# Positions and tables between the next group's transposes, inverse roots by Ln and Exp, weights split during the experts

## The diff under test

PE no longer does `positions` and `table` ahead of the transposes: in the step of group g it does `table` of g - 1 after the first logits of g + 1, and `positions` of g after the second. ACT does the root of g + 1 first, then `front` of g + 1, then `put_ids` and `sums` of g. The inverse root becomes exp(-0.5 ln v), with one table set loaded at the start, and the reciprocal on DVE goes. The attention weights are loaded whole in the middle of the first stage and split by ACT (scaling and rounding) and DVE (the rest) between the expert bodies; POOL has no part in it. The fourth expert's weights are loaded with the first three.

```diff
@@ -290,7 +292,7 @@
             def load_expert(e, b):
                 sp.dma_start(wexp[:, b, :, :], we[bass.ds(e, 1), :, :].rearrange("e (p k) f -> p (e k) f", k=KT)).then_inc(wexp_in[b], 16)
 
-            for b in range(EB - 1):
+            for b in range(EB):
                 load_expert(b, b)
 
             def norm_body(i):
@@ -305,10 +307,14 @@
 
                             load_x(n + 2 * TB, h, j)
 
-            repeated(sp, NG, norm_body)
-
-            sp.wait_ge(weights_split, KT + 1)
-            load_expert(EB - 1, EB - 1)
+            norm_body(0)
+            with sp.Fori(1, NG // 2) as i:
+                norm_body(i)
+            sp.dma_start(raw_qkv[:, :, :], wqkv.rearrange("(p k) n -> p k n", k=KT)).then_inc(raw_in, 16)
+            sp.dma_start(raw_wo[:, :, :], wo.rearrange("(k p) n -> p k n", p=P)).then_inc(raw_wo_in, 16)
+            with sp.Fori(NG // 2, NG - 1) as i:
+                norm_body(i)
+            norm_body(NG - 1)
 
             def expert_loads(i):
                 for b in range(EB):
...
@@ -448,11 +427,6 @@
                 wait(pool, pos_done, k * 2)
                 gp.tensor_tensor(before[:, 1 - h, :, :], before[:, h, :, :], group_sum[:, :, :], ALU.add).then_inc(before_step, 1)
 
-            def split_and_load(c):
-                split_raw(c)
-                if c + 2 <= KT:
-                    load_raw(c + 2)
-
             norm_tiles(0, 0)
 
             def norm_body(i):
@@ -462,12 +436,7 @@
                     count_group(i, h)
 
 
-            for c in range(KT + 1):
-                norm_body(c)
-                split_and_load(c)
-            with pool.Fori(KT + 1, NG - 1) as i:
-                norm_body(i)
-            norm_body(NG - 1)
+            repeated(pool, NG, norm_body)
 
 
             for j in range(TB):
@@ -624,13 +593,14 @@
                     ins = mm(logit_ps[h][:, j * E:(j + 1) * E], xT1[:, j % 2, k, :], wgate[:, k, :], start=(k == 0), stop=(k == KT - 1))
                 ins.then_inc(logits_done, 1)
 
-            def front(i, h):
+            def front(i, h, between=lambda j: None):
                 i, h = group_in_body(i, h)
                 g = i * 2 + h
                 transposes(g, 0)
                 for j in range(1, TB):
                     transposes(g, j)
                     logits(g, h, j - 1)
+                    between(j)
                 logits(g, h, TB - 1)
 
             def positions(i, h):
@@ -663,14 +633,21 @@
 
             def norm_body(i):
                 for h in range(2):
-                    if not (is_first(i) and h == 0):
-                        positions(*group_back(i, h))
-                        table(*group_back(i, h))
-                    if not (is_last(i, NG) and h == 1):
-                        front(i, h + 1)
+                    last, first = is_last(i, NG) and h == 1, is_first(i) and h == 0
+
+                    def between(j):
+                        if j == 1 and not first:
+                            table(*group_back(i, h))
+                        if j == 2:
+                            positions(i, h)
+
+                    if last:
+                        between(1)
+                        between(2)
+                    else:
+                        front(i, h + 1, between)
 
             repeated(pe, NG, norm_body)
-            positions(NG - 1, 1)
             pe.wait_ge(before_step, NB * 3)
             pe.wait_ge(pos_read, NB * 2 - 1)
             mm(count_ps[:, 0:E], ones[:, :], before[:, 0, 0, :], start=True, stop=True)
@@ -845,6 +822,7 @@
         @block.scalar
         def _(act):
             sc = nc.scalar
+            sc.preload_act_table_set("natural_log_exp_and_others")
 
             def norms(g, h, j):
 
@@ -863,7 +841,11 @@
 
             def root_of(g):
                 wait(act, root_wanted, g + 1)
-                sc.activation(root[:, :, :], ve[:, :, :], ACT.Sqrt).then_inc(root_made, 1)
+                sc.activation(log_ve[:, :, :], ve[:, :, :], ACT.Ln).then_inc(log_made, 1)
+                wait(act, log_made, g + 1)
+
+                wait(act, xpx_made, g * TB)
+                sc.activation(inv[:, :, :], log_ve[:, :, :], ACT.Exp, scale=-0.5).then_inc(root_made, 1)
 
             def front(i, h):
                 i, h = group_in_body(i, h)
@@ -905,19 +887,13 @@
 
             def norm_body(i):
                 for h in range(2):
-                    g = i * 2 + h
-                    if not (is_first(i) and h == 0):
-                        put_ids(*group_back(i, h))
                     if not (is_last(i, NG) and h == 1):
-                        root_of(g + 1)
-                    if not (is_first(i) and h == 0):
-                        sums(*group_back(i, h))
-                    if not (is_last(i, NG) and h == 1):
+                        root_of(i * 2 + h + 1)
                         front(i, h + 1)
+                    put_ids(i, h)
+                    sums(i, h)
 
             repeated(act, NG, norm_body)
-            put_ids(NG - 1, 1)
-            sums(NG - 1, 1)
             act.wait_ge(gate_made, 1)
             sc.activation(gb[:, :], ga[:, :], ACT.Exp).then_inc(gate_exp, 1)
 
@@ -931,7 +907,28 @@
                     wait(act, y_copied, n + 1)
                     act.dma_start(yb_rows[bass.ds(n * P, P), :], ysb[:, b, :]).then_inc(ysb_out[b], 16)
 
-            repeated(act, NE, expert_body)
+            def round_weights(c):
+
+                if c < KT:
+                    raw, hi = raw_qkv[:, c, :], wqkv_hi[:, c, :]
+                    if c == 0:
+                        act.wait_ge(raw_in, 16)
+                        act.wait_ge(gvec_scaled, 1)
+                    sc.activation(raw[:, 0:D], raw[:, 0:D], ACT.Identity, scale=gvec_q[:, c:c + 1]).then_inc(raw_scaled, 1)
+                    sc.activation(raw[:, D:3 * D], raw[:, D:3 * D], ACT.Identity, scale=gvec[:, c:c + 1]).then_inc(raw_scaled, 1)
+                    act.wait_ge(raw_scaled, 2 * c + 2)
+                else:
+                    raw, hi = raw_wo[:, :, :], wo_hi[:, :, :]
+                    act.wait_ge(raw_wo_in, 16)
+                sc.activation(hi, raw, ACT.Copy).then_inc(raw_rounded, 1)
+
+            expert_body(0)
+            for c in range(KT + 1):
+                expert_body(c + 1)
+                round_weights(c)
+            with act.Fori(KT + 2, NE - 1) as i:
+                expert_body(i)
+            expert_body(NE - 1)
 
 
             experts_done(act)
@@ -1018,7 +1015,7 @@
         @block.vector
         def _(dve):
             ve_ = nc.vector
-            STATS, ROUTE = 15, 6
+            STATS, ROUTE = 14, 6
 
             def spread(i, h, chain):
 
@@ -1035,12 +1032,9 @@
 
             def factors(g, chain):
 
-                wait(dve, root_made, g + 1)
-
                 wait(dve, xa_made, g * TB)
                 wait(dve, xpx_made, g * TB)
-                chain.did(ve_.reciprocal(inv[:, :, :], root[:, :, :]))
-                chain.settle()
+                wait(dve, root_made, g + 1)
                 chain.did(ve_.scalar_tensor_tensor(tmp8[:, :, :], inv[:, :, :], -0.5, inv[:, :, :], ALU.mult, ALU.mult))
                 chain.settle()
                 chain.did(ve_.tensor_tensor(tmp8[:, :, :], tmp8[:, :, :], ve[:, :, :], ALU.mult))
@@ -1100,6 +1094,8 @@
                 wait(dve, placed, g * 2 + 2)
 
             dve.wait_ge(const_made, CONSTS + SHAPED + B)
+            dve.wait_ge(gvec_in, 16)
+            ve_.tensor_scalar(gvec_q[:, :], gvec[:, :], SCALE, None, ALU.mult).then_inc(gvec_scaled, 1)
             first = Chain(dve, stat_step, 0)
             spread(0, 0, first)
             factors(0, first)
@@ -1155,8 +1151,21 @@
                 for j in range(TB):
                     second_base(i, j)
 
+            def take_off_rounded(c):
+
+                wait(dve, raw_rounded, c + 1)
+                if c < KT:
+                    raw, hi, lo = raw_qkv[:, c, :], wqkv_hi[:, c, :], wqkv_lo[:, c, :]
+                else:
+                    raw, hi, lo = raw_wo[:, :, :], wo_hi[:, :, :], wo_lo[:, :, :]
+                ve_.tensor_tensor(lo, raw, hi.bitcast(F32), ALU.subtract).then_inc(weights_split, 1)
+
             early_expert_body(0)
-            with dve.Fori(1, NB) as i:
+            early_expert_body(1)
+            for c in range(KT + 1):
+                early_expert_body(c + 2)
+                take_off_rounded(c)
+            with dve.Fori(KT + 3, NB) as i:
                 early_expert_body(i)
 
             dve.wait_ge(z_made, NT)
```

More of the change, by code:

```diff
@@ L135, in telephone_moe @@
         gvec = early_sb("gvec", [P, KT])
+        gvec_q = early_sb("gvec_q", [P, KT])
+        raw_qkv = early_sb("raw_qkv", [P, KT, 3 * D])
+        raw_wo = early_sb("raw_wo", [P, KT, D])
         wgate = early_sb("wgate", [P, KT, E])
@@ L143, in telephone_moe @@
         ve = early_sb("ve", [P, 2, TB])
-        root = early_sb("root", [P, 2, TB])
+        log_ve = early_sb("log_ve", [P, 2, TB])
         inv = early_sb("inv", [P, 2, TB])
@@ L180, in telephone_moe @@
```

(7 more changed lines are left out.)

## The program it belongs to

```python
xn = layernorm(x)                                   # eps 1e-5
a  = xn * rsqrt(mean(xn * xn) + 1e-6) * g           # attention: RMS norm, then
q, k, v = split(a @ Wqkv)                           # 16 heads of 32, blocks of 128 tokens,
h  = softmax(mask(q @ k_ext.T / sqrt(32))) @ v_ext  # keys of the block before and of this one
attn = xn + h @ Wo
logits = xn @ wg                                    # experts: the best two of 128
e1, e2 = top2(logits);  g1, g2 = their softmax gates / (g1 + g2)
loc1 = cumsum(one_hot(e1)) at e1 - 1                # place in the expert's list
loc2 = cumsum(one_hot(e2)) at e2 + counts1[e2] - 1
buf[e * 128 + min(loc, 127)] += xn where loc < 128
yb = einsum('ecd,edf->ecf', buf, we)
out = x + attn + g1 * v1 * yb[idx1] + g2 * v2 * yb[idx2]
```

## Where the time went without the edit

| | us |
|---|---|
| median of three runs (lowest, highest) | 2052.28 (2050.48, 2052.72) |
| the profiled execution, its span | 2051.44, 2049.7 |
| PE, DVE, ACT, POOL busy over the span | 1908.7, 1252.8, 976.4, 1137.6 |
| logits of the first and the last group copied (start) | 20.2, 266.1 |
| PE, DVE, ACT, POOL busy in the 80 us from 120 to 200 | 52.16, 64.57, 57.16, 50.52 |
| mean granted clock of TensorE in those 80 us | 0.74 of full speed |
| the same for PE in the 100 us from 400 to 500 (experts) | 100.00 busy, clock 1.00 |

### Profiler output for the unedited kernel

How to read it: one execution, slowest core, us unless ns; L and a number is a source line. 1 busy time by engine, 2 the same in 40 slices (tenths; PEclk the granted TensorE clock), 3 DMA queues, 4 the chain that set the end, 5 groups by cost and what they waited for, 6 DMA issues and landing times.

```text
span 2049.7 us, 46100 instructions
## 1 busy us (share of the span) xinstructions
PE 1908.7 (93%) x14613; PEld 1379.1 (67%) x14628; DVE 1252.8 (61%) x2462; ACT 976.4 (48%) x3133; POOL 1137.6 (56%) x1265
## 2 busy tenths in 40 slices
PE   5666679999999998899999999999999999999997
PEld 5555545555455555677777777777787787787774
DVE  6887632222311111777787777787777777777775
ACT  5677731111111111555555555655555555555554
POOL 5665332222222230676766766666766767766765
PEclk8787779999999999999999999999999999999998
DMA  8655459999999994121221222212112212212211
GB/s 323 212 208 184 164 185 397 407 402 400 389 403 407 400 398 169 58 68 58 82 67 61 77 67 71 72 61 86 57 61 87 63 54 87 67 56 82 67 50 39
DMA packets 113307, 340.59 MB, mean 166 GB/s; under 512 B 14064, under 2 KB 14064, under 8 KB 96880
## 3 DMA queue, kind: packets, MB, share of 16 engines
q1 hardware_dynamic: 73504, 235.18, 30.6%
q0 software_dynamic: 21328, 71.32, 10.8%
q10 hardware_dynamic: 18432, 33.56, 4.3%
HBM read 256.12 MB, written 83.89 MB: 166 GB/s over the span
## 4 chain that ended last, share of the span: by engine, by line
PE 41%; POOL 26%; issue 25%; ACT 4%; DVE 2%; POOLq 1%; DMA 1%; ACTq 0%; DVEq 0%; SPq 0%
PE score_ps L697 21%; POOL probs L499 13%; PE bank L719 6%; POOL y L525 5%; PE score_ps L624 4%; POOL v_change L510 3%; PE score_ps L688 3%; POOL pT_prev L504 2%; PE score_ps L615 2%; PE bank L799 1%; PE bank L789 1%; PE score_ps L767 1%; POOLq L39 1%; POOL slot_now L523 1%; ACT mask_id L890 1%
## 5 line engine op out<-in xcount | busy, mean ns | idle before, releaser
L982 ACT ACTIVATE probs<-merged,nmx 128x128 f32<-128x128 f32 x1024 | 399.2, 391 | 162.2 <-DVE nmx L1240 159.0
L697 PE MATMUL score_ps<-wexp,xT 128*128 128x512 f32 x1024 | 461.5, 594 | 1.5 <-DVE xT L1151 1.5
L504 POOL TENSOR_TENSOR pT_prev<-pT_all,keep_prev 128x512 f32<-128x512 f32 x256 | 300.1, 1172 | 267.7 <-ACT pT_all L961 267.6
L499 POOL TENSOR_TENSOR probs<-probs,rsum 128x512 f32<-128x512 f32 x256 | 316.7, 1237 | 34.5 <-DVE rsum L1249 34.5
L1151 DVE COPY xT<-score_ps 128x512 f32<-128x512 f32 x128 | 88.4, 691 | 391.1 <-PE score_ps L688 390.9
L697 PEld LDWEIGHTS score_ps<-wexp,xT 128*128 128x128 f32 x1024 | 186.8, 192 | 186.4 <-issue 186.4
L719 PE MATMUL bank<-xT_hi,wqkv_hi 128*128 128x256 f32 x1024 | 298.6, 292 | 1.5 <-DVE xT_lo L1209 1.5
L961 ACT ACTIVATE pT_all<-bank 128x512 f32<-128x512 f32 x256 | 153.2, 598 | 304.4 <-PE bank L799 303.9
L719 PE MATMUL bank<-xT_lo,wqkv_hi 128*128 128x256 f32 x1024 | 287.8, 281 | 0.0
L719 PE MATMUL bank<-xT_hi,wqkv_lo 128*128 128x256 f32 x1024 | 287.3, 281 | 0.0
L930 ACT ACTIVATE x<-score_ps 128x512 f32<-128x512 f32 x128 | 76.4, 597 | 433.4 <-PE score_ps L697 433.4
(11 more groups left out here) (164 smaller groups left out, 3378.4 us busy)
## 6 DMA issues: line engine op xcount, KB each, us to landing
wexp<-in_L_ffn_we SPq DMA_DIRECT2D x128, 1024.0 KB, 8.1
yb_rows<-x ACTq DMA_DIRECT2D x128, 256.0 KB, 8.0
x<-in_L_attn_x SPq DMA_DIRECT2D x64, 256.0 KB, 4.3
xa_rows<-xa SPq DMA_DIRECT2D x64, 256.0 KB, 4.1
xpx_rows<-xp SPq DMA_DIRECT2D x64, 256.0 KB, 4.1
xa<-xa_rows SPq DMA_DIRECT2D x32, 512.0 KB, 4.9
acc<-xpx_rows SPq DMA_DIRECT2D x64, 256.0 KB, 4.6
out<-acc SPq DMA_DIRECT2D x64, 256.0 KB, 2.3
```

The lines of the kernel that those rows point to most:

```text
L499: gp.tensor_tensor(part, part, rsum[:, s % 2, :].unsqueeze(2).to_broadcast([P, 4, P]), ALU.mult).then_inc(probs_scaled, 1)
L504: gp.tensor_tensor(pT_prev[:, s % 2, :], pT_all[:, s % 2, :], keep_prev[:, :], ALU.mult).then_inc(pT_made, 1)
L697: ins = mm(y_ps[b % 2][:, :], rowsT[:, b % 2, k, :], wexp[:, b, k, :], start=(k == 0), stop=(k == KT - 1))
L982: ins = sc.activation(probs[:, s % 2, hh * P:(hh + 1) * P], merged[:, s % 2, hh * P:(hh + 1) * P], ACT.Exp, bias=nmx[:, s % 2, hh:hh + 1], ...
```

## On the chip

About level: a run takes 0.34% more time than it did.

| | before | after |
|---|---|---|
| median of 13 runs each, us (lowest, highest) | 2052.2 (2048.08, 2053.75) | 2058.13 (2056.59, 2065.2) |
| ratio after / before | | 1.0034, 95% interval 1.0026 to 1.0042 |
| span of the profiled execution, us | 2049.7 | 2056.5 |
| first logits copied, us | 20.15 | 24.23 |
| last logits (group 16) copied, us | 266.07 | 275.87 |

The forecast was 2074 us, 22 more than before, with a range from 2053 to 2089; measured were 5.9 us more. Between the two traces the 6.8 us of span come about like this: +4.1 us until the first logits, +5.7 us in the 15 periods that follow (from the first to the last logits: 245.92 before, 251.64 after), -3.1 us from the last logits to the experts, +0.1 us in the experts, in which the weights are now split, and nothing more in attention.

A forecast was written before the change was run, and what follows sets the result against it. A group was taken as a loop of PE's stretch and ACT's gap: 2.6 - 0.9 = 1.7 us more, 26 us over 15 groups, 4 us back at the ends, 0 to 2 for the split; 2074 us, range 2053 to 2089.

The forecast's parts named there:

- positions and table in the stretch: PE, before the last logits of each group: moved matmuls lengthen an already dense stretch by about 2.6 us a group.
- table loads, roots and ACT's order: ACT's gap between logits and next transposes: shrinks from 8.0 to about 7.1 us, 0.9 us a group.
- weights split elsewhere: Split moved from POOL to ACT and DVE during the experts: lands in their slack, costing 0 to 2 us.
- what bounds a group: First stage: PE's transposes and logits, some 7.3 us, then ACT alone for 8.0 us, nothing beside them.
- The strongest rival: First transposes and logits: denser PE keeps its clock up, gives back 1.8 us a group, 2047 us; chance of faster 0.11.
- the second step: ACT's inverse root in the gap: Ln needs a further step, adding about 0.3 us a group.
- DVE's factors: After the root in the gap: no longer hidden under table load and sums, adding about 1.4 us a group.
- the split of the weights was off the path on POOL: POOL in the first stage: its splitting held up nothing, so taking it away gains nothing.
- both ends of the stage: Ends of the first stage: 4 us come back, from place no longer holding up rank and two loads going.
- the split in the experts is free: Experts: splitting by ACT and DVE lands in their slack, 0 to 2 us.
- the two loads of the forecast: Ends of the first stage: two table loads go, part of the 4 us that come back.

## Looking back

### Why the prediction had the right side and the wrong size

**The main cause.** The slowdown comes from the matmuls of positions and table, which PE used to do in a gap where it waited for ACT anyway and now does inside the stretch of transposes and logits that every group waits for. With only these put back the changed kernel took 2022.35 instead of 2058.13 us; the stretch fell from 10.4 to 7.4 us and the period from a mean of 16.8 to 14.2. The rest of the change is a gain, and nearly hides this: by the runs, the order costs +35.8 us, the wait for g at the start +4.2 (2058.13 against 2053.95), the weights loaded and split elsewhere give -7.3 (2044.05 against 2051.34 for the kernel before), and what remains, Ln and Exp of one table with ACT's new order, -25.9. This last figure is worked out: 2022.35 less the 4.2 of the wait is 2018.2, which is the kernel with all but the order and the wait, against 2044.05 with the split alone. The four therefore sum to +6.8 by construction (2058.13 less 2051.34); side by side +5.9 was measured. The shares hold for this way of taking the change apart: put into the kernel before by itself, the same order cost 24.9 us (2076.29 us) and not 35.8.

| term, us | forecast | by the runs |
|---|---|---|
| positions and table in the stretch, 15 groups, less what the ends give back | 39 - 4 = 35 | 35.8 |
| table loads, roots and ACT's order | -13.5 | -25.9 |
| weights split elsewhere | 0 to 2 | -7.3 |
| wait for g at the start | none | +4.2 |
| sum | 22 | 6.8 |

**Which steps failed.** Two: the gain of the roots was taken at about half its size, and the split of the weights was taken to be off the path. The first made 12.4 us of the miss, the second 7 to 9; the wait for g, which the forecast had not seen, hid 4.2 of them. That the time rose at all is partly luck: without that wait the changed kernel took 2053.95 us, a ratio to the kernel before of 1.0008 with an interval from 0.9998 to 1.0018, which is not clear of no change.

**Right: what bounds a group.** The prediction took a group as a loop of two pieces, PE's stretch and then ACT's gap, with the moved matmuls lengthening the first. Both traces show that, and 2.6 us a group was forecast for the stretch where the run with the order put back shows periods 2.6 us shorter (3.0 us in the one stretch compared).

**Right: the clock does not pay for it.** The strongest rival was that a denser PE would keep its clock up and do the first transposes and logits in half the time. In the changed kernel the first eight transposes of a group take 1.98 us and the first eight of its logits' matmuls 1.99, against 0.47 for four transposes and 0.89 for eight logits' matmuls further on; in the kernel before, the transposes took 1.98 us as well, and the logits' matmuls 1.62 to 2.06 in the groups read. The granted clock over these two was 0.50, the lower of its levels, and PE had stood idle for 6.6 us just before. The mean granted clock, idle time included, from 200 to 260 us was 0.81 after and 0.77 before.

**Mis-sized: what Ln and Exp and ACT's order give.** Forecast 0.9 us a group; measured 1.6 (periods of 15.8 us with the split alone moved, 14.2 with roots and ACT's order changed as well and PE's order old). The gap fell from 8.0 to 6.6 us in the changed kernel (6.5 with PE's order old), not to 7.1. The two table loads of 1.28 us were right. The forecast added 0.3 us for the second step and 1.4 for DVE's factors, 1.7 in all, and left the root itself, 0.21 us, standing; the changed kernel has 1.52 us from the start of Ln (228.97) to the normalised rows (230.49), with the root inside. That explains about 0.4 of the 0.7 us a group (15 times 0.7 makes 11 us). ACT's timelines give another 0.1, before and then after:

```profile
234.05 1.70 ACT L890 ACTIVATE mask_id<-mask,token_id 128x256 fp32r<-128x256 bf16 x4
...
238.58 0.49 ACT L900 ACTIVATE junk_z<-logit_now,nmax,ir 128x128 f32<-128x128 f32 x1
```

```profile
225.47 1.69 ACT L872 ACTIVATE mask_id<-mask,token_id 128x256 fp32r<-128x256 bf16 x4
227.06 0.48 ACT L882 ACTIVATE junk_z<-logit_now,nmax,ir 128x128 f32<-128x128 f32 x1
...
228.97 0.20 ACT L844 ACTIVATE log_ve<-ve 128x8 f32<-128x8 f32 x1
```

From the start of the ids to the start of the sums it was 4.53 us and is 1.59: 2.94 less, where two loads and the root are 2.77. Without a load between them the sums begin 0.1 us before the ids end. Less 2.94 and 1.52 more is the 1.4 us by which the gap of this group fell; the last 0.2 us of the 1.6 a group stay open. By the Trainium skill, page "ScalarE: Activation LUTs", section "What ACT_TABLE_LOAD costs", a switch of table sets costs a drain of some 1.4 us beside the load of 1.28. The trace does not bear that out here: ACT's root began 0.01 us after its load and the next load 0.02 us after the root.

**Wrong: "the split of the weights was off the path on POOL".** It was on it. DVE operations stood still until POOL's long ones were done (2.79 us for one that takes 0.17, 3.91 for one that takes 0.69), and the factors that every group waits for came late. With loading and splitting moved alone, the kernel took 7.3 us less and its 15 periods 9.0 us less, and the longest such operation fell from 3.91 to 0.69 us. Of the 9.0 us, 2.5 lie in the first period, before POOL splits anything, where its early loads of the weights are the likelier cause; no run separates loads and splitting. The Trainium skill, page "SBUF — State Buffer", section "Who interferes with whom", says that a DVE instruction with two SBUF inputs contends with a GpSimd instruction that reads SBUF, and that this contention is an exclusive lock. The trace agrees: the reciprocal, with one input, ran its 0.20 us while POOL was busy, and the next operation, with two, ended 0.02 us after POOL's. One operation with a single input, a TENSOR_SCALAR of 128x4, was held too (3.38 us instead of 0.17); the same section names `tensor_scalar` among those that can use both port pairs, and no run here shows which mode it was in. The forecast looked at one group near the end of the stage, where periods are 15.4 to 16.3 us; while POOL split they alternated between 16.3 and 18.0, and a list of all periods would have raised the question.

**Missed: the wait for g at the start.** The diff puts a wait for a load, and one small scaling, ahead of DVE's first statistics. g is the tenth load in SP's queue, behind eight of x and the gate's weights, and landed at 10.5 us, where DVE had begun at 6.1. The forecast gave both ends of the stage together -4 us. In the traces the far end gave -3.1 us, near what was foreseen, and the start took +4.1; moving the two lines gave 4.2 us back. The far end's gain is the order's: from the last logits to the end of the kernel it is 1780.6 us in the changed kernel, 1784.4 with PE's order put back and 1783.6 in the kernel before, so no other part of the change gave anything there, the two loads of the forecast included.

**Right: the split in the experts is free.** From the second expert's transposes to attention the kernel took 509.5 us before and 509.6 after.

### What to carry to other kernels

Work that fills an engine's wait cost nothing there; moved among the instructions that the wait leads to, it cost its whole time here, however well it seems to interleave. Before moving it, ask on which engine the chain stands at both places. And read the period of every turn of a loop, not of a convenient few, together with the chain of a long turn: the periods of 17.6 to 18.0 us had a DVE operation on the chain that took several times its usual time. An alternation alone proves nothing. With the weights split elsewhere the periods still go round through 15.4, 16.2, 16.6 and 16.8 to 16.9 us, and with PE's new order put into the kernel before they alternate between 18.3 and 19.2 where POOL splits nothing. A wait added ahead of the first instruction of a stage is priced by when its load lands, so values that are not used before the end of the stage should be waited for at its end.

### What the runs showed of the hardware that was not expected

- POOL held DVE up by whole instructions, not by a share: beside its scalings and subtractions of 128x1536, which take 3.4 to 4.2 us, DVE operations took 2.79, 3.38 and 3.91 us instead of 0.17, 0.17 and 0.69, whatever their size, while `bn_stats` (0.70 us at most) and `reciprocal` (0.20) kept their times.
- Table loads of ACT cost little beyond their 1.28 us each here: the next ACTIVATE began 0.01 to 0.03 us after the load, and all that is lost beside is the 0.1 us by which two ACTIVATEs overlap without one (227.06 against 227.16 in the changed kernel).
- In a loop of equal groups the clock did not rise at the same place each time. With PE's order put back, every fourth group had the second tile's logits at 1.62 to 1.69 us, at a granted clock of 0.52 to 0.55, instead of 0.89 at 1.00, and a period of 15.4 us instead of 13.9 to 14.6.
